# Graph attention block: attention kept in float32 and undivided, mixed onto the own values in PSUM, inputs split after the turn

## What was changed

All attention and value tensors become float32, single. The masked exponentials are no longer divided by their sums (the layer norm behind them removes a factor of a row; its small constant is scaled by the square of the sum instead). They are written twice side by side, turned in float32, masked and used as float32 weights of the mix, which accumulates onto the own values in their PSUM bank, after ScalarE has scaled these in place. The rows are turned in float32, and high and low parts (ScalarE, VectorE) are taken from the turned PSUM bank; the ReLU of layer 0 is in this split. Mean, variance and normalization read PSUM; all of the normalization, ReLU and residual are on VectorE, and GpSimd keeps roots, a few factors and the gain of y. The first norm's application goes to ScalarE. Turned rows have two buffers. The order of all engines is new, and the loop is unrolled over all tiles. Counts of semaphores are renamed throughout (`upto(t)`, `live(t)`).

```diff
-        att = [sb(f"att{i}", [P, 2, 2, NODES], f16) for i in range(LAYERS)]
-        attT = [sb(f"attT{i}", [P, 2, P], f16) for i in range(LAYERS)]
-        hv = [sb(f"hv{i}", [P, 2, 2, D], f16) for i in range(LAYERS)]
+        attT = [sb(f"attT{i}", [P, P], f32) for i in range(LAYERS)]
+        hv = [sb(f"hv{i}", [P, 2, D], f32) for i in range(LAYERS)]
...
 # GpSimd
-            def first_lo(t):
-            def context_eps(layer, t):
-            def norm_affine(layer, t):
-            def second_lo(t):
-            def residual(t):
...
 # ScalarE
+            def first_norm(t):
+                act.activation(z0[:, :], xr[:, t % RING, :], ACT.Identity, bias=s0[:, 11:12],
+                               scale=s0[:, 10:11]).then_inc(n0_z, 1)
+            def high(layer, t):
+                act.activation(hT[layer][:, t % 2, HI, :, :], hT_ps,
+                               (ACT.Copy, ACT.Relu)[layer]).then_inc(hT_hi[layer], 1)
+            def value_out(layer, graph, t):
+                act.activation(hv[layer][:, graph, :], near[graph][:, 0:D], ACT.Copy).then_inc(val_done[layer], 1)
             def self_value(layer, t):
+                act.activation(self_ps[layer][:, 0:D], self_ps[layer][:, 0:D], ACT.Copy,
                                scale=sm[layer][:, 8:9]).then_inc(self_done[layer], 1)
...
 # TensorE
             def transpose_h(layer, t):
-                for part in range(2):
-                    for c in range(KC):
-                        last = pe.transpose(hT_ps[:, part, c, :],
-                                            hrow[layer][:, part, c * P:(c + 1) * P], ident[:, :])
+                rows = (z0, co[0])[layer]
+                for c in range(KC):
+                    last = pe.transpose(hT_ps[:, c, :], rows[:, c * P:(c + 1) * P], ident_f[:, :])
             def transpose_att(layer, t):
+                pe.wait_ge(em_done[layer], upto(t))
+                pe.transpose(attT_ps, em[layer][:, :, :].rearrange("p a j -> p (a j)"),
+                             ident_f[:, :]).then_inc(att_turned[layer], 1)
             def mix(layer, t):
+                pe.wait_ge(self_done[layer], upto(t))
-                for a, b in parts:
-                    for graph in GRAPHS:
-                        last = pe.matmul(dst[rows, 0:D], attT[layer][:, a, rows], hv[layer][:, graph, b, :],
-                                         start=((a, b) == (HI, HI)), stop=(a == LO))
+                for graph in GRAPHS:
+                    rows = slice(NODES * graph, NODES * (graph + 1))
+                    last = pe.matmul(self_ps[layer][rows, 0:D], attT[layer][:, rows], hv[layer][:, graph, :],
+                                     start=False, stop=True, skip_group_check=True)
...
 # TensorE, order of a step
+                on(a, scores, 0); on(a, biases, 0); on(a, own, 0); on(e, project_out)
+                on(a, transpose_att, 0); on(a, neighbours, 0, 0); on(a, neighbours, 0, 1)
+                on(d, project, 1); on(a, mix, 0); on(b, scores, 1); on(b, biases, 1); on(b, own, 1)
+                on(c, transpose_q); on(b, transpose_att, 1); on(b, neighbours, 1, 0)
+                on(a, transpose_h, 1); on(b, neighbours, 1, 1); on(n, transpose_h, 0)
+                on(c, project, 0); on(d, transpose_y); on(b, mix, 1)
...
 # VectorE
-            def row_sums / row_reciprocal / attention / value_lo / context / normalize / first_norm
+            def low(layer, t):
+                h = hT[layer][:, t % 2, :, :, :]
+                if layer == 0:
+                    dve.tensor_tensor(h[:, LO, :, :], hT_ps, h[:, HI, :, :], ALU.subtract).then_inc(hT_lo[0], 1)
+                else:
+                    dve.scalar_tensor_tensor(h[:, LO, :, :], hT_ps, 0.0, h[:, HI, :, :], ALU.max,
+                                             ALU.subtract).then_inc(hT_lo[1], 1)
+            def diagonal(layer, t):       # 128x64, into s[:, 8:9]
+            def context_eps(layer, t):    # two operations on 128x1
             def context_stats(layer, t):
+                dve.wait_ge(mixed[layer], upto(t))
+                dve.bn_stats(sm[layer][:, 10:16], self_ps[layer][:, 0:D]).then_inc(cx_stat[layer], 1)
+            def centre(layer, t):
+                dve.scalar_tensor_tensor(cg[layer][:, :], self_ps[layer][:, 0:D], sm[layer][:, 16:17],
+                                         lnw[:, layer, :], ALU.subtract, ALU.mult).then_inc(cx_done[layer], 1)
+            def rescale(layer, t):
+                dve.scalar_tensor_tensor(co[layer][:, :], cg[layer][:, :], sm[layer][:, 20:21], lnb[:, layer, :],
+                                         ALU.mult, ALU.add).then_inc(co_done[layer], 1)
+            def residual(t):
+                dve.scalar_tensor_tensor(x2[:, t % RING, :], co[1][:, :], 0.0, xr[:, t % RING, :], ALU.max,
+                                         ALU.add).then_inc(x2_done, 1)
```

More of the change, by code:

```diff
@@ L41, with upto @@
 HI, LO = range(2)
[L44 to L67, removed]
+def upto(t, per=1, nth=None):
+    return t * per + (per if nth is None else nth)
 def build(nc, x, adj, w_gcn, b_gcn, ln_w, ln_b, w_in, g_in, w_out, g_out, out):
@@ L75, in build, with live @@
     tiles = x.shape[0] // P
-    groups = tiles // RING
     score_scale = float(D) ** -0.5
+    def live(t):
+        return 0 <= t < tiles
     ctx = ExitStack()
@@ L160, in build @@
         small = ctx.enter_context(nc.psum_tensor("small", [P, 512], f32))
-        bank = [ctx.enter_context(nc.psum_tensor(f"bank{i}", [P, 512], f32)) for i in range(4)]
+        near = [ctx.enter_context(nc.psum_tensor(f"near{i}", [P, 512], f32)) for i in GRAPHS]
+        self_ps = [ctx.enter_context(nc.psum_tensor(f"self{i}", [P, 512], f32)) for i in range(LAYERS)]
+        out_ps = self_ps[1]
         gate_ps = ctx.enter_context(nc.psum_tensor("gate_ps", [P, HALF], f32))
         up_ps = ctx.enter_context(nc.psum_tensor("up_ps", [P, HALF], f32))
-        hT_ps = turn[:, 0:D].bitcast(f16).rearrange("p (a c i) -> p a c i", a=2, c=KC)
+        hT_ps = turn[:, 0:D].rearrange("p (c i) -> p c i", c=KC)
         yT_ps = turn[:, :].bitcast(f16).rearrange("p (c i) -> p c i", c=HC)
         score = [small[:, NODES * i:NODES * (i + 1)] for i in range(LAYERS)]
-        attT_ps = small[:, 128:256].bitcast(f16).rearrange("p (a i) -> p a i", a=2)
+        attT_ps = small[:, 128:256]
         qT_ps = gate_ps[:, 0:D // 2].bitcast(f16).rearrange("p (c i) -> p c i", c=KC)
@@ L257, in build @@
                        (stage_out, wout[:, :, :].rearrange("p c n -> p (c n)"), HC * D // OUT_PIECES))
[L259 to L277, removed]
+        all_steps = range(-1, tiles + 4)
         @block.sync
@@ L290, in load_gcn @@
                                  w_gcn[layer, :, kind, :]).then_inc(gcn_in[layer][kind], 16)
-            load(Tile(0, 0, tiles))
+            load(0)
             load_gcn(0)
@@ L297, in _ @@
                              b_gcn[kind].partition_broadcast(2)).then_inc(bias_in, 16)
-            load(Tile(0, 1, tiles))
+            load(1)
             load_gcn(1)
@@ L301, in _ @@
             sp.dma_start(lnb[:, :, :], ln_b.partition_broadcast(P)).then_inc(vec_in, 16)
-            for n in range(2, RING):
-                load(Tile(0, n, tiles))
+            for t in range(2, RING):
+                load(t)
             sp.dma_start(gin[:, :], g_in.partition_broadcast(P)).then_inc(vec_in, 16)
@@ L309, in _ @@
             sp.dma_start(stage_out.rearrange("p (c n) -> p c n", c=HC), w_out).then_inc(wout_in, 16)
[L311 to L315, removed]
-                    load(new)
[L317 to L323, removed]
+            for s in all_steps:
+                new, old = s + 2, s - 4
+                if live(new) and live(new - RING):
+                    sp.wait_ge(x2_done, upto(new - RING))
+                    load(new)
+                if live(old):
+                    sp.wait_ge(res_done, upto(old))
+                    sp.dma_start(out_t[old, :, :], res[:, old % 2, :]).then_inc(stored[old % 2], 16)
             for r in range(2):
@@ L455, in on @@
+            pool.wait_ge(const_done, 12)
+            for s in all_steps:
+                a, b, c, d, n = s, s - 1, s - 2, s - 3, s + 1
                 def on(tile, do, *which):
-                    if tile.exists():
+                    if live(tile):
                         do(*which, tile)
-                on(c, norm_root, 1)
-                on(n, first_root)
-                on(c, norm_affine, 1)
-                on(n, first_lo)
-                on(c, residual)
-                on(d, gated_gain, 0)
@@ L480, in prepare @@
-            def prepare(s):
                 if s == 0:
@@ L483, in prepare, with strip_ones @@
                     pool.wait_ge(vec_in, 64)
-                elif s == 3:
+                if s == 3:
                     ffn_total(1)
-            pool.wait_ge(const_done, 10)
-            steps(pool, step, prepare)
+                on(c, norm_root, 1)
+                on(d, gated_gain, 0)
+                on(c, quant_root)
```

(243 more changed lines are left out.)

638 lines of the change are left out of this document (205 added, 433 removed).

## The program it belongs to

```python
x = x + gnn(_layernorm(x), adj, ...)
x = x + ffn(_layernorm(x), ...)

def layer(h, params):                                # twice
    u = jnp.einsum('bid,bjd->bij', h, h) / temper
    delta = jax.nn.softmax(u, axis=-1) * adjacency_matrix
    attn = delta / (jnp.sum(delta, axis=-1, keepdims=True) + 1e-10)
    hl, hs, hr = h @ wl.T + b_l, h @ ws.T + b_s, h @ wr.T + b_r
    diag_a = jnp.diagonal(attn, axis1=1, axis2=2)
    ctx = einsum('bij,bjd->bid', attn * upper, hl) + diag_a[..., None] * hs \
        + einsum('bij,bjd->bid', attn * lower, hr)
    return relu((ctx - ctx.mean(-1)) / sqrt(ctx.var(-1) + 1e-12) * g + beta)

# ffn: bitlinear (rmsnorm, round to 8 bits, ternary weights), silu(gate) * up, bitlinear
```

## Where the time went without the edit

| | |
|---|---|
| time, median of 3 runs | 1369.4 us (1367.65 to 1370.0) |
| profiled execution: time, span | 1370.9 us, 1369.2 us |
| TensorE (PE) busy | 1155.3 us, 84% |
| VectorE (DVE) busy | 1192.6 us, 87% |
| ScalarE (ACT) busy | 812.5 us, 59% |
| GpSimd (POOL) busy | 958.0 us, 70% |
| chain that ended last, by engine | POOL 51%, issue 26%, DVE 17%, ACT 3%, PE 2% |
| granted TensorE clock, mean | 0.971 of full |

### Its profile

The page is one execution under the profiler, slowest core; times in us unless marked ns, Lnnn a source line. Parts: engine busy times, 40 slices in busy tenths (PEclk is TensorE's granted clock), DMA queues, the critical chain, the costliest instruction groups (busy, mean ns, idle before and its releaser), DMA issues.

```text
span 1369.2 us, 37316 instructions
## 1 busy us (share of the span) xinstructions
PE 1155.3 (84%) x12099; PEld 674.4 (49%) x12224; DVE 1192.6 (87%) x3758; ACT 812.5 (59%) x1569; POOL 958.0 (70%) x1747
## 2 busy tenths in 40 slices
PE   3455898889888988898889889988998898889884
PEld 1223555555555555555555555555555555555542
DVE  5454999999999999999999999999999999999974
ACT  2454766566556655666566556655665666566653
POOL 1244777777777777777777777777777777777763
PEclk9687999999999999999999999999999999999996
DMA  8000000000000000000000000000000000000000
GB/s 313 1 7 7 27 14 27 27 20 18 25 25 12 25 25 25 12 25 25 25 12 25 25 25 12 25 25 25 12 25 25 25 12 25 25 25 14 20 13 17
DMA packets 29442, 37.65 MB, mean 27 GB/s; under 512 B 11466, under 2 KB 27978, under 8 KB 29140
## 3 DMA queue, kind: packets, MB, share of 16 engines
q1 hardware_dynamic: 29396, 37.07, 8.3%
HBM read 24.48 MB, written 12.58 MB: 27 GB/s over the span
## 4 chain that ended last, share of the span: by engine, by line
POOL 51%; issue 26%; DVE 17%; ACT 3%; PE 2%; POOLq 1%; DVEq 1%; DMA 0%; SPq 0%; ACTq 0%
POOL co L407 8%; POOL cg L404 7%; POOL yg L428 5%; POOL sm L380 4%; POOL sm L366 4%; POOL x L417 4%; POOL sc L366 4%; POOL hrow L412 3%; DVE cx L1028 3%; POOL hrow L376 2%; POOL sy L366 2%; POOL s L366 2%; POOL keep L380 2%; POOL sm L398 1%; DVE sy L1111 1%
## 5 line engine op out<-in xcount | busy, mean ns | idle before, releaser
L756 PE MATMUL bank<-wg,hT 128*64 128x384 f16 x4608 | 418.4, 332 | 1.4 <-DVE wg L910 1.4
L756 PEld LDWEIGHTS bank<-wg,hT 128*64 128x64 f16 x4608 | 247.5, 111 | 134.1 <-issue 33.5
L767 PE MATMUL bank<-wg,hT 128*128 128x384 f16 x1152 | 219.1, 327 | 0.0
L428 POOL TENSOR_TENSOR yg<-y,gout 128x512 f32<-128x512 f32 x128 | 165.8, 1295 | 8.0 <-DVE y L1100 8.0
L558 ACT ACTIVATE ex<-small,sm 128x64 f32<-128x64 f32 x128 | 39.9, 312 | 181.6 <-DVE sm L973 181.5
L775 PE MATMUL small<-ident,att 128*128 128x128 f16 x256 | 36.2, 223 | 130.6 <-DVE att L1010 130.6
L407 POOL TENSOR_TENSOR co<-cg,lnb 128x384 f32<-128x384 f32 x128 | 139.2, 1088 | 10.0
L551 ACT ACTIVATE hT<-turn 128x768 f16<-128x768 f16 x128 | 103.4, 808 | 69.3 <-PE turn L707 69.3
L1015 DVE TENSOR_TENSOR hv<-bank,hv 128x384 f16<-128x384 f32 x256 | 140.7, 550 | 3.0 <-ACT hv L565 0.8
L366 POOL TENSOR_TENSOR sc<-sc,m_half 128x1 f32<-128x1 f32 x64 | 55.3, 864 | 124.5 <-DVE sc L1058 124.5
L767 PEld LDWEIGHTS bank<-wg,hT 128*128 128x128 f16 x1152 | 102.0, 98 | 70.1 <-issue 20.3
(11 more groups left out here) (123 smaller groups left out, 2845.6 us busy)
## 6 DMA issues: line engine op xcount, KB each, us to landing
xr<-x SPq DMA_DIRECT2D x64, 192.0 KB, 2.3
out<-res SPq DMA_DIRECT2D x64, 192.0 KB, 1.9
stage_gcn<-w_gcn SPq DMA_DIRECT2D x6, 576.0 KB, 6.2
stage_in<-w_in SPq DMA_DIRECT2D x1, 3072.0 KB, 16.0
adjr<-adj SPq DMA_DIRECT2D x64, 32.0 KB, 2.0
stage_gcn<-w_out SPq DMA_DIRECT2D x1, 1536.0 KB, 6.1
gout<-g_out SPq DMA_DIRECT2D x1, 512.0 KB, 9.2
lnw<-ln_w SPq DMA_DIRECT2D x1, 384.0 KB, 8.3
```

Of the source, the lines that this page charges most:

```text
L428: pool.tensor_tensor(yg[:, cols], y[:, cols], gout[:, cols], ALU.mult).then_inc(yg_done, 1)
L756: last = pe.matmul(bank[graph][NODES * kind:NODES * (kind + 1), 0:D], hT[layer][:, a, c, cols], wg[:, layer, b, kind, c, :], start=False, ...
L767: last = pe.matmul(bank[2][:, 0:D], hT[layer][:, a, c, :], wg[:, layer, b, SELF, c, :], start=False, stop=(n == 3 * KC - 1))
```

## On the chip

New time over old: 1.082, so slower.

The changed kernel takes 1480.85 us (1477.74 to 1485.17) against 1369.01 us (1367.65 to 1370.0): 1.082 times the time before, interval 1.079 to 1.085. It is slower by 112 us, 1.75 us for each of 64 tiles. The profiled execution's span is 1476.0 us.

The account below looks back on a forecast made before the run. TensorE was taken as the bound: 17.9 to 18.1 us of work plus 0.7 us of waits make 18.7 us a tile, 0.9 less, 58 us in 64 tiles: 1312 us, range 1245 to 1385.

Parts of the forecast that it names:

- The attention wait shrinks ... 0.7 us of waits: TensorE's waits a tile: the 1.7 us attention wait shrinks; turn bank and second layer's attention turn leave 0.7 us.
- Some 3 us less, 15 of 19.6. So TensorE remains: VectorE's work falls some 3 us, to 15 of a 19.6 us tile, so TensorE's floor decides the time.
- Four float32 products and six float32 turns come to about the same: On TensorE, float32 mix costs about the same as float16's 1.4 us a tile; turns cost 0.3 to 0.5 us more.
- The strongest way to the other side: TensorE's float32 products don't overlap, mix +1.4 us, turn-bank waits stay 1.5 us: tile 20.5 us, kernel about 1425 us; slower 0.17.

## Review

### Why the prediction was wrong

**The main cause.** The change is slower because its new order on ScalarE puts the rounding of one tile ahead of the tanh of another. The rounding waits for VectorE's last scale, and VectorE's next step waits for the tanh. VectorE therefore idles 1.26 us in every step. VectorE's steps lie on a loop that closes through the other engines: in a step at full clock through ScalarE's rounding of y (the gated product) and copy of turned rows, VectorE's low part and TensorE's turn of y and mix, and back to VectorE's norm. So those microseconds go straight into the period. With only the tanh moved ahead of the rounding the kernel took 1370.2 us instead of 1480.9, 0.9997 of the time before: this one order is 110.6 of the 111.8 us lost.

**What the 111 us consist of.** The clock of TensorE is 24 us of them: behind its wait of 2.23 us for the masked exponentials the granted clock fell to 0.50 for some microseconds, in about 15 of 50 steps, and these took 22.4 us instead of 21.1. Ten useless products in that wait kept the clock at 1.00 and made the kernel 23.7 us faster (1457.1 us). The wait for the tanh itself is the other 87 us: from these 1457.1 to 1370.2 us, 1.36 us a tile, as a step without disturbance fell from 21.1 to 19.7 us when the tanh was moved. The wait for the exponentials is then 1.13 us and the clock does not fall.

**"The attention wait shrinks ... 0.7 us of waits".** This step, in which TensorE sets the period and waits little, failed, and it is most of the miss. The forecast was 18.7 us a tile, 1312 us in all; the kernel takes 21.5 us a tile. TensorE is idle for 10.2 of 79 us, 2.8 us a tile and 2.1 more than forecast, and busy for 18.7, against 18.1 for the same work at a clock of 1.00 with the tanh moved. The wait at the attention turn alone grew, from 1.7 to 2.3 us a tile. The prediction looked at waits for shared buffers (TensorE's wait at the turn bank is 3.6 us in 400, 0.2 us a tile) and not at the chain that runs through all three engines in program order: VectorE's scale, ScalarE's rounding and tanh, VectorE's gate, norm and exponentials, ScalarE's rounding of y and copy of turned rows, TensorE's turn and mix. Each of these engines is idle for part of the step, and the loop is still full. The same pattern stands in the kernel a second time: ScalarE copies the turned rows behind its rounding of y, and VectorE waits 1.51 us for that copy in every step even with the tanh moved. What another order would gain there was not tried. Of the 169 us between the forecast and the measured time the place of the tanh is 110.6, a hold-up of VectorE told next is 45.0, and the last 13 us were not taken apart.

**"Some 3 us less, 15 of 19.6. So TensorE remains".** This forecast of VectorE's work was too low: it is busy 63.6 of 79 us at 21.5 us a tile, 17.3 us. One part is shown: the masked exponentials of layer 0 take 1.22 us beside GpSimd's product with the gain of y and 0.28 us in layer 1, where GpSimd is still. The prediction subtracted the two old writes of attention at means of 0.56 and 0.73 us, which hold 0.83 and 1.09 us in layer 0 against 0.29 and 0.35 in layer 1. That looks like the same hold-up, though no run tried it there; it was counted as saved, and 0.94 us came back in the new step. Another part is the way of adding: neighbouring VectorE instructions overlap in the trace (one ends at 706.57 us, the next began at 706.49), so full durations taken off a busy time take off too much. The rest was not broken down. With the tanh moved and that product put later on GpSimd, the kernel took 1325.2 us. So a time near the forecast of 1312 us could be reached, behind two orders.

**"Four float32 products and six float32 turns come to about the same".** The sum was right, its parts less so. With the tanh moved and the clock whole, TensorE's work is 72.6 of 79 us at 19.7 us a tile, 18.1 us, as forecast (17.9 to 18.1). But the mix, forecast at no extra cost, takes 1.7 us instead of 1.4, and the turns, forecast at 0.3 to 0.5 us more, take 1.1 instead of 1.0: two errors that cancel, which is luck. The float32 mix was worth only 10 us: with the tanh moved, a float16 mix took 1360.0 us against 1370.2. The strongest way to the other side, as the prediction had it, put the loss on float32 products that don't overlap, 1.4 us more, and on the turn bank. They do overlap: the trace has two instructions for each product, and four of 0.51 us take 0.87 us together. The loss came from elsewhere. (Its sum of 20.5 us also leaves out the 0.3 to 0.5 us for the turns; with them it is 20.8 to 21.0.)

**A gain that turned into a loss.** The changed kernel with a float16 mix and its order untouched took 1547.5 us, 67 us more than with the float32 mix, though that takes 2.4 times as long on TensorE (1.7 against 0.7 us a tile). Less work made more idle, and idle made the clock fall in 44 of 47 steps. With ten useless products in the wait the same kernel took 1444.8 us.

### What to carry to other kernels

When the busy shares of all engines fall and the time rises, follow one period of the chain of waits through the in-order queues and look for an instruction whose inputs are ready but which stands behind one whose inputs are not. Moving one such line was worth 110.6 us here. Don't forecast from an engine's busy sum when that engine is one link of a loop; add up the loop.

### What the runs showed of the hardware

**TensorE's clock.** In the changed kernel a wait of 2.23 us was followed by a granted clock of 0.50, the level of 1.2 GHz, in about 15 of 50 steps. With the tanh moved, a wait of 1.13 us was so in none from 200 to 1300 us. With the tanh moved and a float16 mix, most waits last 1.65 us and the clock stays; it fell to 0.50 in one step of 55, behind a wait of 1.96 us, and that step took 21.1 us instead of 19.5. With the float16 mix alone a pair of 0.60 and 2.23 us, 0.33 us of work between, made 44 of 47 steps long. The price, 1.3 us a disturbed step of the changed kernel, is over half of the wait itself. The Trainium skill ("TensorE: Matmul & The Clock Gate", What's actually happening) says that the default state is throttled and that activity releases the throttle; the traces agree, with 1.00 in the steady part when ten useless products filled the wait of the changed kernel. That it would cost 24 us in the middle of a kernel whose TensorE is 87% busy was not expected.

**VectorE beside GpSimd.** The timelines of VectorE and GpSimd in the changed kernel:

```profile
719.12 1.22 DVE L848 SCALAR_TENSOR_TENSOR em<-ex,adjr 128x128 f32<-128x128 f32 x1
```

```profile
718.92 1.27 POOL L336 TENSOR_TENSOR yg<-y,gout 128x512 f32<-128x512 f32 x1
```

The VectorE step, two operands from SBUF, ends 0.15 us after GpSimd's product does (720.34 and 720.19 us). With the tanh moved and that product put later, it runs beside VectorE's result, which has one operand in PSUM and takes its usual 0.61 us:

```profile
711.34 0.61 DVE L991 SCALAR_TENSOR_TENSOR res<-self,keep,x 128x384 f32<-128x384 f32 x1
711.21 1.27 POOL L336 TENSOR_TENSOR yg<-y,gout 128x512 f32<-128x512 f32 x1
```

The Trainium skill ("SBUF — State Buffer", Terms) says that VectorE and GpSimd arbitrate for a port pair that is held for a whole instruction, and that the loser is blocked; the trace agrees for this pair, 0.94 us lost, and with the product at another place the step took 0.29 us.
